# A four-layer graph network on one core: layer 1 with finished edge scores stored in its first pass, and the two sums of a group set apart

## The chip, the cores and the metric

One core of one Trainium2 chip runs the whole program. The metric is the device time of one execution in microseconds (us); a time of the kernel is the median of several runs.

## The reference

Four graph layers run one after the other over 6250 nodes and 206250 edges (self loops among them), each followed by a residual addition and a layer norm. Layers 1 and 3, which the change touches, come to this:

```python
# layer 1, attention with 4 heads of 32 channels
xp = (feats @ W_src.T).reshape(n, H, C)
e = leaky_relu(a_src[src] + a_dst[dst], 0.2)     # a_* = sum(xp * att_*, -1)
m = segment_max(e, dst, n)
ex = exp(e - m[dst])
alpha = ex / (segment_sum(ex, dst, n)[dst] + 1e-16)
out = segment_sum(alpha[:, :, None] * xp[src], dst, n) + feats @ W_res.T + bias
# layer 3, an edge network: h of every edge, normalized over the edges, relu, summed by row
h = relu(batch_norm(concat([x[row], x[col], edge_attr]) @ W1 + b1))
out = segment_sum(h @ W2 + b2, row, n) / (counts + 1) + x
```

## The kernel before

The edges are sorted once by destination and once by source into chunks of 128, so that two chunks (a pair) belong to one tile of 128 nodes. Four chunks make a group; there are 428 groups. Each pass over the edges is a loop over groups with rings of four slots. A gather of a node table is done by GpSimd, one indirect DMA for a chunk. A sum into a node tile is a product with a hot matrix (L1259: iota compared with the node number, one row for an edge), added to the accumulator by VectorE, a pair at a time, at an address that is loaded from a map of tile numbers (`load_tiles`, L840 on TensorE, L1105 on VectorE).

The order on each engine is written out by `pipeline` (L332): a list of stages with leads, such as `(hot_of, 3)`: at the step for group g the stage runs for group g + 3. An engine takes its instructions in the order of that list, and a wait holds up what stands behind it. Semaphore counts are computed by `when`.

Layer 1 has two passes. In the first (L1a) GpSimd gathers the rows `xp` with the source's four scores (L647), TensorE turns the hot matrix in bf16 (L903) and spreads the scores over the partitions (L979, float32), VectorE takes the maximum of each pair against the turned matrix (L1397) and raises the maximum of the tile (L1415), and ScalarE copies the turned matrix (L753) and stores the gathered rows in order of edges (L786). In the second (L1b) SyncE loads these rows (L528) and the records (L522), VectorE makes the hot matrix in float32 (L1259), TensorE turns it (L905), ScalarE copies it (L753), TensorE multiplies it with the scores and maxima of the destination (`score_edges`, L990), VectorE finishes the arguments in three small operations (L1444, L1447, L1450), ScalarE takes the exponential (L794), VectorE weights the rows (L1456), TensorE multiplies the rows with the hot matrix (`scatter_hot`, L892) and VectorE adds the two sums of the group, one behind the other (L1278).

The last pass of layer 3 (L3b) loads the hidden rows, makes the hot matrix (L1555), takes the maximum with a floor (L1589), multiplies (L1086) and adds the two sums of the group (L1599).

Three lists set the order of the work around the change:

```python
# L994, TensorE in L1b
pipeline(pe, [(score_edges, 2), (turn_hot(p1b), 3), (scatter_hot(p1b, ROW, p1b.weighted), 1)])
# L1458, VectorE in L1b
pipeline(dve, [(weight_rows, 1), (hot_of(p1b, stD, free_when_summed(p1b)), 3),
               (add_sums(p1b, mapD, ROW), 0), (edge_args, 2)])
# L1600, VectorE in L3b: hot matrix (lead 3), floor (2), both sums (0)
```

## Time and profile before

| what | value |
|---|---|
| median of 3 runs | 14692.91 us (14686.6 to 14693.44) |
| the profiled execution | 14663.32 us, its span 14661.5 us |
| busy share: PE, DVE, ACT, POOL | 65%, 52%, 25%, 57% |
| mean granted TensorE clock | 0.836 of full speed |

PE is TensorE, PEld its weight loads, DVE VectorE, ACT ScalarE, POOL GpSimd, SP SyncE; a q behind a name is the engine's sequencer. A busy share is a mean over stages of unlike limits, so the stages are read one by one: which engine has no idle time there, and what ends the idle time of the others. In a timeline row the time in brackets is how long the engine stood idle before the instruction, and what ended that.

### The profile page before, as it was taken

What the parts mean: (1) busy time and instruction counts of PE and PEld (TensorE: products, weight loads), DVE (VectorE), ACT (ScalarE), POOL (GpSimd) and SP (SyncE); (2) the same over time, 40 slices, a digit from 0 to 9 for tenths busy, and PEclk for the clock granted to TensorE, in tenths of its full rate; (3) what the DMA queues carried; (4) which work ended last, traced back from release to release, by engine and by line L of the source; (5) the groups of instructions that cost most, each with busy time, mean ns of one, the idle gap of its engine ahead of it and who ended that gap; (6) DMA issues with size and microseconds to landing.
All of it is one profiled execution on the core that took longest, in us unless ns stands there. A gap on an engine that the chain in (4) does not pass through costs nothing. (4 is left out here: it accounts for less than half of the span.)

```text
span 14661.5 us, 245031 instructions
## 1 busy us (share of the span) xinstructions
PE 9561.5 (65%) x57136; PEld 7507.0 (51%) x57137; DVE 7608.6 (52%) x21736; ACT 3603.6 (25%) x9953; POOL 8352.7 (57%) x8474
## 2 busy tenths in 40 slices
PE   3661006777777768888878885777777677777665
PEld 2330005666665657777767773444445444444454
DVE  7771003333336767777767775444444322222698
ACT  2000002222220021111112223777776222222000
POOL 4777777777771037777730002777775577777200
PEclk7665555555558989999999998999999999999997
DMA  3222001222226734444454441222223233333653
GB/s 105 94 105 76 7 7 48 56 56 56 57 56 144 168 72 109 109 109 109 109 88 91 90 90 36 53 53 53 53 54 40 83 105 105 105 105 105 124 149 95
DMA packets 1757927, 1219.70 MB, mean 83 GB/s; under 512 B 1066438, under 2 KB 1449660, under 8 KB 1753276
## 3 DMA queue, kind: packets, MB, share of 16 engines
q0 software_dynamic: 270720, 462.07, 13.8%
q1 hardware_dynamic: 1131788, 407.61, 12.6%
q10 hardware_dynamic: 355376, 349.53, 7.0%
q8 instruction: 17, 0.28, 0.0%
q14 instruction: 26, 0.21, 0.0%
HBM read 723.11 MB, written 487.81 MB: 83 GB/s over the span
## 5 line engine op out<-in xcount | busy, mean ns | idle before, releaser
L647 POOL DMA_INDIRECT gathered<-y_table,staged_src x1712 | 1716.2, 1002 | 2052.3 <-DMA staged_src<-rec_by_src 1523.5
L647 POOL DMA_INDIRECT gathered<-xp_table,staged_dst x1712 | 1627.2, 950 | 1386.2 <-issue 1273.3
L667 POOL DMA_INDIRECT gathered<-q_table,staged_rounds x1712 | 1683.5, 983 | 721.1 <-issue 603.5
L628 POOL DMA_INDIRECT rows_by_dst<-gathered,staged_src x1712 | 1701.2, 994 | 535.7 <-issue 484.5
L618 POOL DMA_INDIRECT rec_by_src<-staged_nat x1612 | 1606.0, 996 | 636.6 <-issue 476.7
L979 PE MATMUL bank<-ident,gathered 128*128 128x128 f32 x13696 | 1669.3, 281 | 404.1 <-DMA gathered<-xp_table,staged_dst 393.8
L979 PEld LDWEIGHTS bank<-ident,gathered 128*128 128x128 f32 x13696 | 1591.5, 194 | 470.9 <-issue 403.5
L1014 PE MATMUL bank<-wide,gathered 128*128 128x384 f32 x3424 | 1314.7, 507 | 718.5 <-DMA gathered<-y_table,staged_src 264.6
L807 ACT ACTIVATE wide<-hot,staged_src 128x128 f32<-128x128 f32 x5136 | 1591.1, 388 | 692.8 <-PE bank L1014 594.3
L1397 DVE CUSTOM_DVE_ANT_0 wide<-bank,hotT 128x256 f32<-128x256 f32 x3424 | 1247.7, 421 | 574.2 <-PE bank L979 341.7
L753 ACT ACTIVATE hotT<-bank 128x512 f32<-128x512 bf16 (+1 forms) x856 | 511.2, 597 | 2952.7 <-DVE chunk_max L1397 1798.2
L1292 DVE TENSOR_TENSOR region<-iota,staged_src 128x200 bf16<-128x200 f32 x428 | 158.3, 370 | 2072.9 <-DMA staged_src<-rec_by_src 2071.1
L1505 DVE TENSOR_TENSOR region<-region,bank 128x512 f32 x856 | 588.3, 687 | 1145.6 <-PE bank L1019 1145.4
L1565 DVE TENSOR_TENSOR wide<-bank,gathered 128x512 f32<-128x512 f32 x428 | 295.9, 691 | 1655.2 <-PE bank L1065 820.8
L1014 PEld LDWEIGHTS bank<-wide,gathered 128*128 128x128 f32 x3424 | 594.2, 194 | 1028.0 <-DVE region L1505 601.9
L913 PE MATMUL bank<-ident,hot 128*128 128x128 bf16 x1712 | 267.6, 312 | 1265.8 <-DVE hot L1294 1265.5
L1071 PE MATMUL bank<-sq,ones 128*128 128x512 f32 x856 | 491.3, 656 | 636.7 <-ACT sq L830 636.7
L927 PE MATMUL bank<-region,hotT 128*128 x3424 | 882.9, 440 | 2.9
L913 PEld LDWEIGHTS bank<-ident,hot 128*128 128x128 bf16 x1712 | 195.9, 144 | 1324.5 <-issue 1068.3
L927 PEld LDWEIGHTS bank<-region,hotT 128*128 128x128 f32 x3424 | 768.5, 329 | 13.3 <-issue 2.1
L923 PE MATMUL bank<-kind_table,region 100*128 100x8 f32 x1712 | 436.5, 366 | 447.7 <-ACT region L763 446.5
L923 PEld LDWEIGHTS bank<-kind_table,region 100*128 100x128 f32 x1712 | 396.5, 322 | 536.8 <-ACT region L763 392.1
(277 smaller groups left out, 17739.7 us busy)
## 6 DMA issues: line engine op xcount, KB each, us to landing
xp_edges<-gathered ACTq DMA_DIRECT2D x428, 264.0 KB, 2.1
gathered<-xp_edges SPq DMA_DIRECT2D x428, 264.0 KB, 2.8
region<-rows_by_dst SPq DMA_DIRECT2D x428, 262.0 KB, 3.1
rows_by_dst<-region ACTq DMA_DIRECT2D x28, 3930.0 KB
hidden<-wide ACTq DMA_DIRECT2D x428, 256.0 KB, 2.1
wide<-hidden SPq DMA_DIRECT2D x216, 256.0 KB, 2.8
gathered<-hidden SPq DMA_DIRECT2D x212, 256.0 KB, 3.1
rows_by_dst<-gathered,staged_src POOLq DMA_INDIRECT x1712
```

The lines of the kernel that those rows point to most:

```text
L618: pool.indirect_dma_start(out=recS_dram, out_offset=offset(stN[:, q, u, SREC:NREC].bitcast(I32)), in_=stN[:, q, u, 0:SREC], in_offset=None ...
L628: pool.indirect_dma_start(out=rows_dram, in_=G[:, q, u, 0:XROW], in_offset=None, out_offset=offset(stS[:, q, u, DST_POS:DST_POS + 1].bitca ...
L647: pool.indirect_dma_start(out=G[:, q, u, 0:width], out_offset=None, in_=table, in_offset=offset(st[:, q, u, 0:1].bitcast(I32))).then_inc(s ...
L667: pool.indirect_dma_start(out=G[:, q, u, 0:FEAT], out_offset=None, in_=q_table, in_offset=offset(stM[:, h, q, u, 0:1].bitcast(I32))).then_ ...
L753: act.activation(hotT[:, q % 2].rearrange("p u n -> p (u n)"), turned16[q % 2] if ps is p1a else banks[4 + q % 2], ACT.Copy, scale=scale, ...
L807: ins = act.activation(wide[:, u, b, :], hot[:, q, u, :], ACT.Copy, scale=stS[:, q, u, 4 + b:5 + b])
L923: pe.matmul(banks[2 + q % 2][:, j * PAIR * BASES:(j + 1) * PAIR * BASES], kindT[:, q % 2, j * P:(j + 1) * P], kind_table[0:KINDS, :], star ...
L927: ins = pe.matmul(banks[q % 2][:, u * P:(u + 1) * P], hotT[:, q % 2, u, :], X[:, ds(tiles[u // PAIR], 1), :], start=True, stop=True)
L979: ins = pe.matmul(banks[2 * j + h // 2][:, at_:at_ + P], score.to_broadcast([P, P]), ident, start=True, stop=True)
L1014: ins = pe.matmul(to[:, 0:wide_bases], G[:, q, u, 0:FEAT], wide[:, u, 0:BASES - 1].rearrange("p b n -> p (b n)"), start=first, stop=final)
L1397: ins = dve.tensor_tensor_reduce(out=wide[:, h, 2 * j:2 * j + 2, :], in0=banks[2 * j + h // 2][:, at_:at_ + PAIR_EDGES] .rearrange("p (u n ...
L1505: dve.tensor_tensor(to, to, banks[2 * (q % 2) + j].unsqueeze(1), ALU.add).then_inc(p2.added, 1)
```

## The change

In L1a the destination's scores are now added to the source's and passed through the leaky relu before the rows are stored: ScalarE makes a second, plain copy of the turned hot matrix (`plain_hotT`), TensorE multiplies it with the score table (`score_dst`), VectorE sums, adds and applies the slope (`edge_scores`), and the store waits for that. The float32 score table is held as three bf16 pieces (`split_scores`), so that these products run in bf16; VectorE adds the pieces. Tile numbers for TensorE are loaded eight at a time, for four groups. The staging of records in L1a waits for the gather instead of the store.

In L1b only the maximum is still fetched, in three bf16 pieces, with one load of four tile numbers for two groups. The hot matrix is made and turned in bf16 and cast to float32 by ScalarE (`cast_hot`) for the sums. The leads are new: records are staged four groups ahead, the hot matrix is made six groups ahead and turned four ahead, the edge arguments three, the weighting two, and the two sums of a group stand on either side of the next hot matrix; VectorE's tile numbers are loaded behind the weighting. In L3b the two sums of a group are set apart in the same way.

```diff
...
+SPLIT = 3
+PIECES = SPLIT * HEADS
+att3_at = LAYERS + BASES * RELS
+att3 = region[:, att3_at:att3_at + BUCKETS * PIECES].bitcast(BF16).rearrange(
+    "p (t s k h) -> p t s k h", s=2, k=SPLIT, h=HEADS)
...
-e_lrelu = sb("e_lrelu", [P, 2, GROUP, HEADS])
...
+plain16 = sq.rearrange("p q u n -> p (q u n)").bitcast(BF16)[:, 0:2 * GROUP * P].rearrange(
+    "p (q u n) -> p q u n", q=2, u=GROUP)
+flat16 = wide.rearrange("p q u n -> p (q u n)").bitcast(BF16)[:, 0:RING * GROUP * P].rearrange(
+    "p (q u n) -> p q u n", q=RING, u=GROUP)
...
+s_plain = sem("l1a_plain_turned")
+s_score = sem("l1a_scores_of_edges")
+s_edge = sem("l1a_edge_steps")
+s_cast = sem("l1b_hot_cast")
...
+presets += [(p1b.turned, RING), (s_cast, RING), (s_plain, 2), (s_score, 2)]
...
+                elif ps is p1a:
+                    if q == 0:
+                        sp.wait_ge(s_gathered[q], 64 * i)
+                        sp.wait_ge(ps.hot, when(i, q, -3))
+                    else:
+                        sp.wait_ge(ps.hot, when(i, q, -2 if q == RING - 1 else -3))
+                        sp.wait_ge(s_gathered[q], 64 * i)
...
-                if ps is p1a:
-                    sp.wait_ge(s_rows_stored[q], 16 * i + 16)
-                elif ps is p2:
+                if ps is p2:
...
-        pipeline(sp, [(stage, 0)] + ([(also, 0)] if also is not None else []))
+        pipeline(sp, [(stage, RING), (also, 0)] if also is not None else [(stage, 0)])
...
     def load_rows(i, q):
...
-    def copy_hotT(ps, scale=1.0, bias=0.0):
-        def f(i, q):
-            act.wait_ge(ps.turned, when(i, q, 1 if ps is p1b else 5))
-            if ps is p1a:
-                act.wait_ge(p1a.weighted, 8 * i + (2 * q + 2))
-            elif ps is p1b:
-                act.wait_ge(ps.spread, when(i, q, 1))
-            else:
-                act.wait_ge(ps.summed, when(i, q, 3))
-            act.activation(hotT[:, q % 2].rearrange("p u n -> p (u n)"),
-                           turned16[q % 2] if ps is p1a else banks[4 + q % 2], ACT.Copy,
-                           scale=scale, bias=bias).then_inc(ps.hotT, 1)
-        return f
+    def plain_hotT(i, q):
+        act.wait_ge(p1a.turned, when(i, q, 5))
+        act.wait_ge(s_score, when(i, q, 1))
+        act.activation(plain16[:, q % 2].rearrange("p u n -> p (u n)"), turned16[q % 2], ACT.Copy
+                       ).then_inc(s_plain, 1)
+    def absent_hotT(i, q):
+        act.wait_ge(p1a.weighted, 8 * i + (2 * q + 2))
+        act.activation(hotT[:, q % 2].rearrange("p u n -> p (u n)"), turned16[q % 2], ACT.Copy,
+                       scale=ABSENT, bias=-ABSENT).then_inc(p1a.hotT, 1)
+    def cast_hot(i, q):
+        act.wait_ge(p1b.hot, when(i, q, 1))
+        act.wait_ge(p1b.summed, when(i, q, 1))
+        act.activation(hot[:, q], flat16[:, q], ACT.Copy).then_inc(s_cast, 1)
+    def copy_hotT(i, q):
+        act.wait_ge(p1b.turned, when(i, q, 5))
+        act.wait_ge(p1b.spread, when(i, q, 1))
+        act.activation(plain16[:, q % 2].rearrange("p u n -> p (u n)"), turned16[q % 2], ACT.Copy
+                       ).then_inc(p1b.hotT, 1)
...
     def turn_back(i, q):
...
     def store_rows(i, q):
...
-        act.wait_ge(s_gathered[q], p1a.gathered(i))
+        act.wait_ge(s_edge, 12 * i + (3 * q + 3))
...
-    pipeline(act, [(store_rows, 1), (copy_hotT(p1a, ABSENT, -ABSENT), 2)])
+    pipeline(act, [(plain_hotT, 2), (absent_hotT, 2), (store_rows, 0)])
...
-    pipeline(act, [(copy_hotT(p1b), 3), (exponentials, 2)])
+    pipeline(act, [(copy_hotT, 3), (exponentials, 2), (cast_hot, 3)])
...
     def scatter_hot(ps, width, ready=None):
...
         def f(i, q):
-            pe.wait_ge(ps.hot, when(i, q, 1))
+            pe.wait_ge(s_cast, when(i, q, 5))
...
             for u in range(GROUP):
-                if ps is p1a:
-                    ins = pe.transpose(turned16[q % 2][:, u * P:(u + 1) * P], hot16[:, q, u, :], ident16)
-                else:
-                    ins = pe.transpose(banks[4 + q % 2][:, u * P:(u + 1) * P], hot[:, q, u, :], ident)
+                ins = pe.transpose(turned16[q % 2][:, u * P:(u + 1) * P],
+                                   (hot16 if ps is p1a else flat16)[:, q, u, :], ident16)
...
+    tiles_ahead = {}
+    def pick_pieces(i, q, side, done, ahead):
+        if q % ahead == 0:
+            _, tiles_ahead[done] = nc.values_load_multi_w_load_instructions(
+                mapD[0:1, ds(8 * i + 2 * q, PAIRS_OF_GROUP * ahead)], engines=[mybir.EngineType.PE], min_val=0,
+                max_val=BUCKETS - 1, skip_runtime_bounds_check_because="the maps hold tiles")
+        tiles = tiles_ahead[done][q % ahead * PAIRS_OF_GROUP:]
+        for u in range(GROUP):
+            ins = pe.matmul(banks[6 + q % 2][:, PIECES * u:PIECES * (u + 1)], plain16[:, q % 2, u, :],
+                            att3[:, ds(tiles[u // PAIR], 1), side].rearrange("p t k h -> p (t k h)"),
+                            start=True, stop=True)
+        ins.then_inc(done, 1)
...
     def turn_src(i, q):
...
-    pipeline(pe, [(turn_hot(p1a), 2), (spread_scores, 0)])
+    def score_dst(i, q):
+        pe.wait_ge(s_plain, when(i, q, 3))
+        if not (isinstance(i, int) and i == 0 and q < 2):
+            pe.wait_ge(s_edge, 12 * i + (3 * q - 5))
+        pick_pieces(i, q, 0, s_score, RING)
+    pipeline(pe, [(turn_hot(p1a), 2), (score_dst, 0), (spread_scores, 0)])
...
     def score_edges(i, q):
...
         pe.wait_ge(p1b.used, when(i, q, 1))
-        tiles = load_tiles(mapD, i, q)
-        for u in range(GROUP):
-            ins = pe.matmul(banks[6 + q % 2][:, 2 * HEADS * u:2 * HEADS * (u + 1)], hotT[:, q % 2, u, :],
-                            att[:, ds(tiles[u // PAIR], 1), 0:2 * HEADS], start=True, stop=True)
-        ins.then_inc(p1b.spread, 1)
+        pick_pieces(i, q, 1, p1b.spread, 2)
     pe.wait_ge(s_selfexp, 2)
-    pipeline(pe, [(score_edges, 2), (turn_hot(p1b), 3), (scatter_hot(p1b, ROW, p1b.weighted), 1)])
+    pipeline(pe, [(score_edges, 2), (scatter_hot(p1b, ROW, p1b.weighted), 0), (turn_hot(p1b), 4)])
...
         def f(i, q):
...
-            dve.tensor_tensor((hot16 if ps is p1a else hot)[:, q], iota4,
+            dve.tensor_tensor((hot16 if ps is p1a else flat16 if ps is p1b else hot)[:, q], iota4,
...
+    def split_scores(side, part):
+        rest = part
+        for k in range(SPLIT):
+            piece = att3[:, :, side, k, :]
+            then(dve.tensor_copy(piece, rest))
+            if k < SPLIT - 1:
+                then(dve.tensor_tensor(selfw2, rest, piece, ALU.subtract))
+                rest = selfw2
+    split_scores(0, att[:, :, 0:HEADS])
+    def sum_pieces(q):
+        return banks[6 + q % 2][:, 0:GROUP * PIECES].rearrange("p (u k h) -> p u h k", u=GROUP, k=SPLIT)
+    def edge_scores(i, q):
+        dve.wait_ge(s_score, when(i, q, 3))
+        dve.tensor_reduce(e_sum[:, q % 2], sum_pieces(q), AX_X, ALU.add).then_inc(s_edge, 1)
+        dve.wait_ge(s_edge, 12 * i + (3 * q + 1))
+        dve.tensor_tensor(e_arg[:, q % 2], e_sum[:, q % 2], G[:, q, :, FEAT:ROW], ALU.add).then_inc(s_edge, 1)
+        dve.wait_ge(s_edge, 12 * i + (3 * q + 2))
+        dve.scalar_tensor_tensor(out=G[:, q, :, FEAT:ROW], in0=e_arg[:, q % 2], scalar=0.2, in1=e_arg[:, q % 2],
+                                 op0=ALU.mult, op1=ALU.max).then_inc(s_edge, 1)
     def max_of_pair(j):
         def f(i, q):
...
     pipeline(dve, [(hot_of(p1a, stD, free_when_turned(p1a)), 4), (max_of_pair(0), 1), (raise_max(0), 0),
-                   (max_of_pair(1), 1), (raise_max(1), 0)])
+                   (max_of_pair(1), 1), (edge_scores, 1), (raise_max(1), 0)])
...
+    split_scores(1, a_max)
...
-        sc = banks[6 + q % 2][:, 0:GROUP * 2 * HEADS].rearrange("p (u k) -> p u k", u=GROUP)
-        dve.tensor_tensor(e_sum[:, q % 2], G[:, q, :, FEAT:ROW],
-                          sc[:, :, 0:HEADS], ALU.add).then_inc(p1b.scaled, 1)
-        dve.wait_ge(p1b.scaled, 8 * i + (2 * q + 1))
-        dve.scalar_tensor_tensor(out=e_lrelu[:, q % 2], in0=e_sum[:, q % 2], scalar=0.2,
-                                 in1=e_sum[:, q % 2], op0=ALU.mult, op1=ALU.max).then_inc(p1b.scaled, 1)
-        dve.wait_ge(p1b.scaled, 8 * i + (2 * q + 2))
-        dve.tensor_tensor(e_arg[:, q % 2], e_lrelu[:, q % 2], sc[:, :, HEADS:2 * HEADS], ALU.subtract
+        dve.tensor_reduce(e_sum[:, q % 2], sum_pieces(q), AX_X, ALU.add).then_inc(p1b.scaled, 1)
+        dve.wait_ge(p1b.scaled, when(i, q, 1))
+        dve.tensor_tensor(e_arg[:, q % 2], G[:, q, :, FEAT:ROW], e_sum[:, q % 2], ALU.subtract
...
     def weight_rows(i, q):
...
-    pipeline(dve, [(weight_rows, 1), (hot_of(p1b, stD, free_when_summed(p1b)), 3),
-                   (add_sums(p1b, mapD, ROW), 0), (edge_args, 2)])
+    def free_when_cast(i, q):
+        dve.wait_ge(p1b.turned, when(i, q, 1))
+        dve.wait_ge(s_cast, when(i, q, 1))
+    def add_rows_of(j):
+        def f(i, q):
+            if j == 0:
+                tiles_now[1] = load_tiles(mapD, i, q)
+                dve.wait_ge(p1b.summed, when(i, q, 5))
+            dve.wait_ge(p1b.added, 8 * i + (2 * q + j + 8))
+            to = acc[:, ds(tiles_now[1][j], 1), 0:ROW]
+            dve.tensor_tensor(to, to, pair_out(q, j, ROW).unsqueeze(1), ALU.add).then_inc(p1b.added, 1)
+        return f
+    pipeline(dve, [(edge_args, 3), (weight_rows, 2), (add_rows_of(0), 0),
+                   (hot_of(p1b, stD, free_when_cast), 6), (add_rows_of(1), 0)])
...
-    def add_hidden(i, r):
-        tiles = load_tiles(mapS, 2 * i + r // RING, r % RING)
-        dve.wait_ge(p3b.summed, wave(i, r, 5))
-        for j in range(PAIRS_OF_GROUP):
+    tiles_of = {}
+    def add_hidden(j):
+        def f(i, r):
+            if j == 0:
+                tiles_of[0] = load_tiles(mapS, 2 * i + r // RING, r % RING)
+                dve.wait_ge(p3b.summed, wave(i, r, 5))
...
-            to = acc[:, ds(tiles[j], 1), 0:FEAT]
+            to = acc[:, ds(tiles_of[0][j], 1), 0:FEAT]
             dve.tensor_tensor(to, to, pair_out(r % RING, j, FEAT).unsqueeze(1), ALU.add).then_inc(p3b.added, 1)
-    pipeline(dve, [(hot_of_round(p3b, hot, ROUNDS_OF, lambda i, r: dve.wait_ge(p3b.summed, wave(i, r, 1))), 3),
-                   (floor_hidden, 2), (add_hidden, 0)], ring=WAVE)
+        return f
+    pipeline(dve, [(add_hidden(0), 0),
+                   (hot_of_round(p3b, hot, ROUNDS_OF, lambda i, r: dve.wait_ge(p3b.summed, wave(i, r, 1))), 3),
+                   (add_hidden(1), 0), (floor_hidden, 2)], ring=WAVE)
```


## Rows read from the trace of the kernel before

**Rows 1.** Stretches: layer 0, L1a, L1b, L3b; busy us (instructions) by engine, clock, DMA.

```profile
2250.00:4250.00 2000.00, 1414.70 (x6916) 1272.59 (x6917) 771.04 (x2307) 588.28 (x1535) 1520.10 (x1530) 0.50 0.23 56
5600.00:7200.00 1600.00, 1306.63 (x11500) 1252.98 (x11499) 1179.06 (x6070) 190.54 (x319) 1211.28 (x1277) 0.99 0.46 109
7700.00:8700.00 1000.00, 806.52 (x6597) 743.74 (x6596) 746.03 (x2308) 231.14 (x660) 0.00 (x0) 1.00 0.44 90
13800.00:14400.00 600.00, 386.10 (x2566) 325.64 (x2565) 545.84 (x1283) 0.00 (x0) 0.00 (x0) 0.97 0.51 149
```

**Rows 2.** Timeline in L1a: start us, us, engine, line, operation, count [idle before <-releaser].

```profile
6501.48 0.94 POOL L647 DMA_INDIRECT gathered<-xp_table,staged_dst  x1 [0.31 <-issue]
...
6502.78 0.39 PE L903 MATMUL bank<-ident,hot 128*128 128x128 bf16 x4
...
6504.12 3.83 PE L979 MATMUL bank<-ident,gathered 128*128 128x128 f32 x32 [0.95 <-DMA gathered<-xp_table,staged_dst]
...
6504.52 0.16 DVE L1415 TENSOR_TENSOR att<-att,chunk_max 128x4 f32 x1
6504.60 0.68 DVE L1259 TENSOR_TENSOR hot<-iota,staged_dst 128x512 bf16<-128x512 f32 x1
...
6506.35 0.42 DVE L1397 CUSTOM_DVE_ANT_0 wide<-bank,hotT 128x256 f32<-128x256 f32 x1 [1.07 <-PE bank L979]
```

**Rows 3.** DMA issues in L1a: count, size, median us to landing.

```profile
xp_edges<-gathered ACTq DMA_DIRECT2D x319, 264.0 KB, 2.1
```

**Rows 4.** Timeline in L1b, all engines, one period.

```profile
8200.72 0.69 DVE L1456 TENSOR_TENSOR gathered<-gathered 128x512 f32<-128x512 f32 x1 [0.55 <-ACT gathered L794]
...
8201.40 1.05 PE L990 MATMUL bank<-att,hotT 128*128 x8 [0.55 <-issue]
...
8202.31 0.64 PE L905 MATMUL bank<-ident,hot 128*128 128x128 f32 x4
8202.40 0.29 DVE L1278 TENSOR_TENSOR region<-region,bank 128x132 f32 x1 [0.15 <-DVE region L1278]
8202.67 0.17 DVE L1444 TENSOR_TENSOR e_sum<-gathered,bank 128x16 f32<-128x16 f32 x1
...
8202.78 1.07 PE L892 MATMUL bank<-gathered,hot 128*128 128x132 f32 x8
8202.87 0.17 DVE L1447 SCALAR_TENSOR_TENSOR e_lrelu<-e_sum 128x16 f32<-128x16 f32 x1
...
8204.40 1.05 PE L990 MATMUL bank<-att,hotT 128*128 x8 [0.55 <-issue]
```

**Rows 5.** Line L528, the load of rows in L1b: time to landing.

```profile
DMA to landing us min/median/max: 2.6/2.8/3.7
```

**Rows 6.** Timeline at the end of L1b, VectorE.

```profile
8828.23 0.69 DVE L1456 TENSOR_TENSOR gathered<-gathered 128x512 f32<-128x512 f32 x1 [0.46 <-ACT gathered L794]
...
8829.00 0.29 DVE L1278 TENSOR_TENSOR region<-region,bank 128x132 f32 x1
```

**Rows 7.** Line L841, loads of tile numbers on TensorE: count, ns min/median/max, first and last.

```profile
L841 PEldq TENSOR_LOAD <-map_dst x428: 517/521/532, 7531.2 to 8828.1; - x143
```

**Rows 8.** Timeline in L3b, VectorE.

```profile
14101.72 0.28 DVE L1599 TENSOR_TENSOR region<-region,bank 128x128 f32 x1
14102.15 0.29 DVE L1599 TENSOR_TENSOR region<-region,bank 128x128 f32 x1 [0.15 <-DVE region L1599]
14102.35 0.68 DVE L1555 TENSOR_TENSOR hot<-iota,staged_rounds 128x512 f32<-128x512 f32 x1
...
14102.95 0.69 DVE L1589 TENSOR_TENSOR gathered<-gathered,row_gamma 128x512 f32<-128x512 f32 x1
...
14103.56 0.28 DVE L1599 TENSOR_TENSOR region<-region,bank 128x128 f32 x1
```

**Rows 9.** Line L1191, a reduction of 128x400: count, ns min/median/max, first and last.

```profile
L1191 DVE TENSOR_REDUCE pos_f<-sq x403: 569/570/571, 142.4 to 1170.5; 128x8 f32<-128x400 f32 x135
```

## Prediction

> **What bounds the kernel now.** I read four views in this order: the stretches by stage, then for each of the three touched stages its timeline, then the landing times and the register loads.
>
> The stretches give the period of a group of four chunks (428 groups in each stage). The first pass of layer 1 (L1a) shows 1277 indirect gathers, four to a group, in 1600 us: 5.01 us a group [rows 1]. The second pass (L1b) shows 2308 VectorE instructions, seven to a group, in 1000 us: 3.03 us. The last pass of layer 3 (L3b) shows 1283, four to a group, in 600 us: 1.87 us. The edits lie in these three, so only these are worked out.
>
> L1a is bound by GpSimd. Each gather takes 0.94 us with 0.31 us of "issue" ahead of it [rows 2]; four make 5.0 us, the period. TensorE waits 0.95 us for a gather to land and VectorE waits 1.07 us for TensorE [rows 2]; over the stretch they are busy 4.09 and 3.69 us of each 5.01 [rows 1].
>
> L1b is bound by a loop through three engines, although VectorE is busy for only 2.26 us of 3.03 [rows 1]. TensorE scores a group at 8201.40, turns the next at 8202.31, ScalarE copies the turned bank, and only then are two tile numbers loaded and the next scoring starts, at 8204.40 [rows 4]: 0.91 + 2.09 = 3.00 us, the steady period. A load of two numbers takes 0.52 us [rows 7] and lies partly bare as the 0.55 us of "issue" ahead of the scoring [rows 4]. VectorE pays beside it: the weighting waits 0.55 us for the exponential, and the second sum 0.15 us for the first [rows 4].
>
> L3b is bound by VectorE: 0.91 of the stretch is busy [rows 1], and the one idle piece is the same 0.15 us between two sums [rows 8].
>
> **L1a, part by part.** Added on VectorE per group: a reduction of 48 elements to 16 and two operations on 16. A reduction of 400 takes 0.57 us [rows 9] and an operation on 16 takes 0.17 [rows 4]; between these, 48 elements give 0.20 (bounds 0.17 and 0.57). A dependent one starts 0.03 us after the end of the one ahead of it (e_sum, then e_lrelu [rows 4]), so that is 0.23 + 0.20 + 0.17 = 0.60 us: 3.69 + 0.60 = 4.29 of 5.01. It sits where VectorE waits 1.07 us; if that cover were gone, it would cost 0.60. Added on TensorE: four bf16 products of 12 columns. The nearest rows are four bf16 transposes, 0.39 us [rows 2], and from above eight float32 products, 1.05 us [rows 4]; I take 0.39, as the stationary is the same bf16 tile: 4.09 + 0.39 = 4.48; the upper bound makes 5.14. The load of eight tile numbers once in four groups is bounded by 0.52 us (one load) and 2.08 (four of them): 0.13 to 0.52 a group if nothing hides it; it is hidden, as the 3.83 us of products queued ahead are longer. Added on ScalarE: one copy like the 0.6 us one that is now all its work in 5.01 us [rows 1]. A gain is excluded, since GpSimd's own instructions stay. So L1a costs 0, at worst (5.14 - 5.01) x 428 = +56 us.
>
> The store moves: it now waits for the edge scores. Queued behind it on ScalarE are the next group's two copies, which have two groups' time. GpSimd's gather four groups on waits for the store. Today a group lands at 6504.12 [rows 2], some 6.4 us after its first gather began, if its last is the one of 6501.48 (an issue is 1.25 us, three before it 3.75). From landing to the end of its maxima is 5.5 us (the next hot matrix starts 6504.60 + 5.01), scores 0.6, store 2.1 [rows 3]: 6.4 + 5.5 + 0.6 + 2.1 = 14.6 us, against four periods, 20 us. It does not bind. The staging of records on SyncE's queue waits for the gather instead of the store, so it comes earlier.
>
> **L1b.** The turning is moved two groups ahead of the scoring (leads 4 and 2), so copy and load lie behind a whole group of other work; the loop of 3.00 us is opened. What is late next is the larger of three periods.
>
> (a) VectorE in its new order, start to start: reduction 0.23; subtraction 0.10 (a small operation leads an independent next one by 0.08, L1415 to L1259 [rows 2]; upper bound 0.20); weighting to first sum 0.77, because the tile load now stands right behind the weighting: at the end of the pass, where no hot matrix lies between, the sum started 0.77 after the weighting [rows 6] (0.61 if the load were quite hidden, as from the floor to the sum [rows 8]); first sum to hot matrix 0.20 and hot matrix to second sum 0.61, as such neighbours stand in L3b [rows 8]; second sum to the next small operation 0.27 [rows 4]. Sum 2.18; with the two lower values 2.00. Gone are the 0.55 us for the exponential (edge arguments now lead the weighting by a group), the 0.15 us, and one operation of 16.
>
> (b) The loop of the row buffers: the second sum of a group releases the scatter two groups on, 1.07 us of products [rows 4]; this releases the load of the rows four groups on, 2.8 us to landing [rows 5]; VectorE's reduction waits for that. Three hand-overs at 0.1 are an estimate from the 0.03 and 0.15 us within VectorE [rows 4]. The loop closes over two periods: (1.07 + 2.8 + 0.3) / 2 = 2.09; with the longest landing, 3.7 [rows 5], 2.54. Queued behind that wait on VectorE is the rest of the group, and TensorE's scatter waits for its weighting.
>
> (c) TensorE: scatter 1.07, transposes and scores in bf16 0.39 each (0.64 and 1.05 before [rows 4]), 1.85; if half a load were bare, 2.1. ScalarE: 0.6 + 0.2 + 0.6 for the added cast to float32, 1.4; the scatter now waits for that cast, but it is made three groups ahead, from a hot matrix that is made six ahead, so nothing is queued behind it.
>
> (a) and (b) lie within 0.1 of each other and both vary, so I add 0.1 to the larger, a choice, and the 0.03 by which the mean exceeds the steady period today: 2.31. That saves (3.03 - 2.31) x 428 = 308 us. Ends: 2.0 (-441) and 2.65 (-163).
>
> **L3b.** Two sums set apart: first sum to hot matrix 0.20, hot matrix to second sum 0.60, second sum to floor 0.20, floor to first sum 0.61 [rows 8], 1.61 us against 1.84 steady. The tile load stands behind the floor, queued while the hot matrix runs. TensorE's scatter now starts behind the floor, takes 1.20 us [rows 1], and is needed 1.61 us later: covered, by 0.3. So 0.23 x 428 = 98 us less; ends 0 and, with the mean of 1.87 for 1.84, 111.
>
> A rule of the Trainium skill speaks against this (VectorE: DVE Perf Modes, section The DRAIN you can't avoid): a semaphore between chained VectorE operations costs nothing extra, the pipeline is emptied anyway. The rows differ: with the wait the second sum starts 0.43 us after the first, and the next operation, without one, 0.20 us after the second [rows 8]. By the rule L3b would save 0; by the rows, 98.
>
> **Once.** Score tables are split in five steps twice. The first lies beside the tables' store. The second (200 elements a step, an estimate of 0.3 us each from the 0.17 for 16 and 0.57 for 400 [rows 4, 9]) and deeper pipelines that fill: +5 us.
>
> **Sum.** -308 - 98 + 0 + 5 = -401 us. The profiled execution took 14663.3 us (span 14661.5), so 14262; the median of the runs stands 29.6 us above it, 14692.9: the forecast for the median is 14292.
>
> **The rivals.**
> 1. The row buffers bind in L1b (loop b with slower landings, since the same bytes now move in three quarters of the time). For: its 2.09 is next to VectorE's 2.18. Against: the transfer share of 0.44 [rows 1] would rise to 0.58 only. At 2.6 us: (2.6 - 3.03) x 428 = -184, with L3b and the rest -277, 14416.
> 2. Setting the sums apart gives nothing: an operation starts late whether or not a semaphore is between. The 0.23 us then stays in L3b, and in L1b likewise, 2.54: -210 + 5, 14488. Against it are the starts in [rows 8]. (This is the rule of the Trainium skill's page above.)
> 3. L1a turns TensorE-bound, because scores cost their upper bound: 14292 + 56 = 14348. Against: 0.95 us of waiting today.
> 4. Slower than before: TensorE falls to its lower clock in L1b. In the layer-0 stage it is granted 0.50, the 1.2 GHz level, at 0.71 busy [rows 1]. Shorter bf16 work could do the same here. At half the clock (c) doubles to 3.7 us, (3.7 - 3.03) x 428 = +287 in L1b, with L3b and the rest +194: 14887. It decides as soon as (c) passes 3.25 us. Against: L3b keeps 0.97 with TensorE busy 0.64, and L1b would be busy 1.85/2.31 = 0.80.
> 5. It doesn't do what it says (the loop in L1b stays closed): then only L3b is left, 14600.
>
> **How the numbers follow.** Chances: forecast 0.62, rival 1 0.17, rival 2 0.06, rival 3 0.07, rival 4 0.04, rival 5 0.04. The range leaves rivals 2, 4 and 5 out (0.14 together): below, L1b at 2.1 and L3b at its best, 14292 - 90 - 13, 14190; above, rival 1 with some of rival 3, 14440. Faster by over 0.2% (29 us, about what a measurement of this kernel can tell from no change): 0.94; within 0.2%: 0.02; slower: 0.04.
>
> **What would show it.** L1a: 1277 gathers in 1600 us as now, and TensorE still waiting for gathers. L1b: some 433 groups in 1000 us, no "issue" ahead of the scoring, no wait of the weighting for the exponential; if (b) binds, the reduction's idle time is put down to the load of the rows. L3b: 1.64 us a group and no wait of one sum for the other. Wrong if L1a's gathers wait for stores, or if the sums do not start 0.2 us ahead of what follows them.

## The result, and the profile after

The changed kernel takes 14329.06 us in the median of four runs (14320.71 to 14338.72), the kernel before 14691.67 beside it. The ratio is 0.9754, with a 95% interval of 0.9743 to 0.9766: 363 us faster. The forecast was 14292, with 14190 to 14440 as its range. The profiled execution took 14320.7 us (span 14318.9).

Three stretches answer to [rows 1]. The columns are the stretch, its length, busy us (and instructions) of PE, PEld, DVE, ACT and POOL, the granted clock of TensorE, the share of the DMA engines and GB/s:

```profile
5600.00:7200.00 1600.00, 1338.75 (x12653) 1293.67 (x12652) 1367.40 (x6966) 377.48 (x633) 1213.96 (x1266) 0.99 0.44 108
7750.00:8250.00 500.00, 360.21 (x3389) 319.20 (x3389) 443.40 (x1273) 281.73 (x635) 0.00 (x0) 0.95 0.55 116
13500.00:14000.00 500.00, 343.96 (x2438) 294.74 (x2438) 493.52 (x1221) 0.00 (x0) 0.00 (x0) 1.00 0.57 170
```

- The first pass of layer 1 (L1a) has 1266 gathers in 1600 us, 11 fewer than before: 5.06 us a group of four, not 5.01.
- The second pass (L1b) has six VectorE instructions to a group now: 1273 / 6 = 212 groups in 500 us, 2.36 us a group (3.03 before). VectorE is busy 0.89 of it.
- The last pass of layer 3 (L3b) still has four: 1221 / 4 = 305 in 500 us, 1.64 us a group (1.87 before), VectorE busy 0.99.

The lengths of these stages between like events of the two traces (first to last event of the profiled executions):

| stage, from what to what | before, us | after, us | difference | forecast |
|---|---|---|---|---|
| L1a, first gather to last | 2168.8 | 2189.1 | +20 | 0 |
| last gather to first exponential of L1b | 33.7 | 31.9 | -2 | +5 |
| L1b, first exponential to last | 1295.5 | 1006.8 | -289 | -308 |
| L3b, first sum to last | 798.3 | 700.7 | -98 | -98 |
| untouched: scatter of layer 0 | 2226.2 | 2235.0 | +9 | |
| untouched: the two gather passes behind L1b | 4497.1 | 4502.1 | +5 | |

The span of the profiled executions fell by 342.6 us, the median by 363: the profiled execution lay 28 us below the median before the change (14663.3 against 14691.7) and 8 us below it after (14320.7 against 14329.1).

VectorE in L1b, one period of its timeline (start us, us, engine, line, operation [idle before <-releaser]), answers to [rows 4] and [rows 6]:

```profile
8001.37 0.21 DVE L1507 TENSOR_REDUCE e_sum<-bank 128x16 f32<-128x48 f32 x1
8001.61 0.17 DVE L1509 TENSOR_TENSOR e_arg<-gathered,e_sum 128x16 f32<-128x16 f32 x1
8001.70 0.68 DVE L1515 TENSOR_TENSOR gathered<-gathered 128x512 f32<-128x512 f32 x1
8002.56 0.29 DVE L1527 TENSOR_TENSOR region<-region,bank 128x132 f32 x1 [0.17 <-PE bank L919]
8002.87 0.69 DVE L1300 TENSOR_TENSOR wide<-iota,staged_dst 128x512 bf16<-128x512 f32 x1
8003.48 0.28 DVE L1527 TENSOR_TENSOR region<-region,bank 128x132 f32 x1
8003.68 0.20 DVE L1507 TENSOR_REDUCE e_sum<-bank 128x16 f32<-128x48 f32 x1
```

Start to start: 0.24, 0.09, 0.86, 0.31, 0.61, 0.20, in all 2.31 us. Over all 296 periods from 7750 to 8450 us the means of these six steps are 0.24, 0.09, 0.85, 0.26, 0.61 and 0.32, in all 2.36. VectorE runs through its order almost without a stop. The waits of L1b, 7750 to 8450 us (engine, what waits <- for what: us in total, times, longest):

```profile
PE bank L944 <- issue: 59.3, 129, 0.6
DVE region L1527 <- issue: 30.0, 167, 0.2
DVE region L1527 <- PE bank L919: 9.6, 56, 0.2
DVE e_sum L1507 <- PE bank L944: 9.4, 25, 0.6
DVE e_sum L1507 <- DMA gathered<-xp_edges: 0.2, 1, 0.2
```

The first sums (L1527) wait up to 0.17 us, by "issue" in 167 of some 297 groups: the load of tile numbers that stands behind the weighting. Where the releaser named is TensorE's product, it is the same load: in the period shown the products of the group that is summed had ended at 8000.35, 2.2 us ahead of the sum, while the load of its tile numbers ran from 8001.73 to 8002.23 and ended 0.33 us ahead of it. So it is in the whole stretch: where a first sum waits, its products ended 1.7 us or more ahead of it and the load 0.25 to 0.33 us. The reduction (L1507) waits for scores in 25 groups, and for loaded rows once, for 0.2 us. TensorE's scoring (L944) has "issue" in 129 groups, at most in every other one: the load of four numbers.

VectorE in L3b answers to [rows 8]:

```profile
13700.22 0.28 DVE L1673 TENSOR_TENSOR region<-region,bank 128x128 f32 x1
13700.42 0.69 DVE L1660 TENSOR_TENSOR gathered<-gathered,row_gamma 128x512 f32<-128x512 f32 x1
13701.02 0.29 DVE L1673 TENSOR_TENSOR region<-region,bank 128x128 f32 x1
13701.23 0.69 DVE L1626 TENSOR_TENSOR hot<-iota,staged_rounds 128x512 f32<-128x512 f32 x1
13701.83 0.28 DVE L1673 TENSOR_TENSOR region<-region,bank 128x128 f32 x1
```

No sum waits for a sum; each neighbour follows at 0.20 or 0.60 us, and a group takes 1.61.

In L1a the gathers themselves became longer. One line of the program, all its instructions: count, ns of one at min/median/max, first and last start. First the kernel before:

```profile
L647 POOL DMA_INDIRECT gathered<-xp_table,staged_dst x1712: 938/945/1427, 5332.7 to 7500.5; - x191
```

After:

```profile
L666 POOL DMA_INDIRECT gathered<-xp_table,staged_dst x1712: 942/947/1463, 5345.0 to 7533.1; - x191
```

The median is the same; the sums, in the page's costliest groups, are 1627.2 us before and 1642.6 after, and the idle time ahead of them 1386.2 and 1393.7. So 15 of some 20 us are gathers that last longer; the other 5 lie in a few gaps between gathers of up to 10 us in the last 100 us of the pass, which the kernel before has too (20 us above the usual gap there, 25 here) and which stay open. Where a gather lasted longer:

```profile
5502.73 0.69 DVE L1300 TENSOR_TENSOR hot<-iota,staged_dst 128x512 bf16<-128x512 f32 x1 [0.49 <-issue]
5502.79 1.45 POOL L666 DMA_INDIRECT gathered<-xp_table,staged_dst  x1 [0.31 <-issue]
...
5504.54 0.95 POOL L666 DMA_INDIRECT gathered<-xp_table,staged_dst  x1 [0.30 <-issue]
```

The one-hot of VectorE starts 0.06 us ahead of the gather, and the gather takes 1.45 us instead of 0.95. This was in no part of the forecast, and several experiments go after it.

### The profile page after: what moved, and what is told of

Its sections match the earlier page's. It is cut to its first block and busy times, and to the rows that moved or that the text cites. A ratio compares the mean times of both kernels' runs of the same rounds, so it can differ in the third digit from the quotient of the medians.

```text
span 14318.9 us, 249677 instructions
## 1 busy us (share of the span) xinstructions
PE 9268.5 (65%) x57136; PEld 7240.2 (51%) x57137; DVE 7773.9 (54%) x22602; ACT 4129.5 (29%) x10809; POOL 8380.1 (59%) x8474
## 5 line engine op out<-in xcount | busy, mean ns | idle before, releaser
L666 POOL DMA_INDIRECT gathered<-xp_table,staged_dst x1712 | 1642.6, 959 | 1393.7 <-issue 1288.2
L1460 DVE CUSTOM_DVE_ANT_0 wide<-bank,hotT 128x256 f32<-128x256 f32 x3424 | 1246.9, 420 | 231.3 <-PE bank L1019 223.2
L1333 DVE TENSOR_TENSOR region<-iota,staged_src 128x200 bf16<-128x200 f32 x428 | 158.2, 370 | 2084.1 <-DMA staged_src<-rec_by_src 2080.7
L1576 DVE TENSOR_TENSOR region<-region,bank 128x512 f32 x856 | 588.9, 688 | 1142.2 <-PE bank L1060 1141.5
L845 ACT ACTIVATE hotT<-bank 128x512 f32<-128x512 f32 x428 | 255.6, 597 | 1692.1 <-PE bank L1093 1692.1
L919 PE MATMUL bank<-gathered,hot 128*128 128x132 f32 x3424 | 544.9, 307 | 195.0 <-DVE region L1527 191.3
```

The lines of the kernel that those rows point to most:

```text
L666: pool.indirect_dma_start(out=G[:, q, u, 0:width], out_offset=None, in_=table, in_offset=offset(st[:, q, u, 0:1].bitcast(I32))).then_inc(s ...
L919: ins = pe.matmul(pair_out(q, u // PAIR, width), hot[:, q, u, :], G[:, q, u, 0:width], start=(u % PAIR == 0), stop=(u % PAIR == PAIR - 1))
L1460: ins = dve.tensor_tensor_reduce(out=wide[:, h, 2 * j:2 * j + 2, :], in0=banks[2 * j + h // 2][:, at_:at_ + PAIR_EDGES] .rearrange("p (u n ...
L1576: dve.tensor_tensor(to, to, banks[2 * (q % 2) + j].unsqueeze(1), ALU.add).then_inc(p2.added, 1)
```

## The experiments

Chips differ: the kernel before took 14635 to 14753 us in the runs below. So totals are compared as ratios to the kernel before on the same chip (the changed kernel: 0.9754), and stages by their traces.

### L3b: the sums together again

```diff
-            pipeline(dve, [(add_hidden(0), 0), (hot_of_round(p3b, ...), 3),
-                           (add_hidden(1), 0), (floor_hidden, 2)], ring=WAVE)
+            pipeline(dve, [(hot_of_round(p3b, ...), 3), (floor_hidden, 2), (add_hidden, 0)], ring=WAVE)
```

> The last pass of the hidden rows has its old VectorE order back: one-hot, floor, then both sums of a group one behind the other; layer 1 stays as changed. Theory (a sum that waits for the sum ahead of it starts 0.2 us later, and work between the two fills that time): that pass goes back from 1.64 to about 1.87 us a group, 0.23 us x 428 = 98 us, so 14329 + 98 = about 14427 us, with the lost time in front of the second sum. Rival (such a wait costs nothing extra; the saving seen in that pass came from the layer-1 edits ahead of it): the time stays at 14329 us within 20.

Measured: 14427.67 us, a ratio of 0.9834 (0.9818 to 0.9851), so 0.0080 or about 117 us above the changed kernel. The pass took 804.4 us instead of 700.7, 104 us more. VectorE's timeline there:

```profile
13801.56 0.28 DVE L1670 TENSOR_TENSOR region<-region,bank 128x128 f32 x1
13801.99 0.29 DVE L1670 TENSOR_TENSOR region<-region,bank 128x128 f32 x1 [0.15 <-DVE region L1670]
13802.19 0.69 DVE L1626 TENSOR_TENSOR hot<-iota,staged_rounds 128x512 f32<-128x512 f32 x1
```

A sum that waits for the sum ahead of it starts 0.43 us after it; the one-hot, which does not wait, 0.20 us after the second. That 0.23 us in each of 428 groups is the whole saving in L3b. The rule of the Trainium skill (VectorE: DVE Perf Modes, section The DRAIN you can't avoid) that a semaphore between chained operations costs nothing extra, measured there on copies, does not hold for these sums, and 14329 by that rule is refuted.

### L1b: the sums together

```diff
-            pipeline(dve, [(edge_args, 3), (weight_rows, 2), (add_rows_of(0), 0),
-                           (hot_of(p1b, ...), 6), (add_rows_of(1), 0)])
+            pipeline(dve, [(edge_args, 3), (weight_rows, 2), (add_rows_of(0), 0), (add_rows_of(1), 0),
+                           (hot_of(p1b, ...), 6)])
```

> In the layer-1 sum pass the two sums of a group stand one behind the other, ahead of the one-hot; the tile numbers still load behind the weighting. Theory: the second sum waits about 0.2 us for the first, which the one-hot hid; 2.36 -> about 2.56 us a group, 0.2 x 428 = 86 us more, 14415 us (40 to 100 more). Rival (a wait between two instructions of one engine is free, or the pass is bound by TensorE or by the row buffers): 14329 us within 20.

Measured: 14380.71 us, ratio 0.9799 (0.9782 to 0.9815), 0.0045 or about 65 us above the changed kernel. The stretch shows 1671 / 6 = 278.5 groups in 700 us, 2.51 us a group against 2.36, which is 67 us in 428 groups:

```profile
7750.00:8450.00 700.00, 519.64 (x4454) 467.70 (x4453) 596.16 (x1671) 355.66 (x836) 0.00 (x0) 0.87 0.52 109
```

Its waits on VectorE:

```profile
DVE region L1527 <- DVE region L1527: 43.6, 278, 0.2
DVE region L1527 <- issue: 29.7, 165, 0.2
```

The wait of one sum for the other is back in every group, 43.6 us, and the load of the tile numbers is as bare as it was. So setting the sums apart is worth about 0.15 us a group in L1b, and the two effects are separate. (L1a was 2212.6 us long here, with the same program: see below.)

### L1b: TensorE turns three groups ahead

```diff
-            pipeline(pe, [(score_edges, 2), (scatter_hot(p1b, ...), 0), (turn_hot(p1b), 4)])
+            pipeline(pe, [(score_edges, 2), (scatter_hot(p1b, ...), 0), (turn_hot(p1b), 3)])
```

> In the layer-1 sum pass TensorE turns the one-hot three groups ahead instead of four; nothing else differs. Theory (the pass was bound by turn -> ScalarE copy -> scoring in TensorE's own order, and the fourth group of lead opened that loop): a period holds score 0.34, product 1.17, turn 0.39, copy 0.60, some 0.3 of gaps and half of the 0.98 us that four tile numbers take to load, about 3.2 us against 2.36, so 0.84 x 428 = 360 us more, 14690 us, with TensorE waiting for the copy. Rival (VectorE's own order is what binds with either lead): 14329 us within 30.

Measured: 15184.48 us, ratio 1.0349: slower than the kernel before, and 500 us beyond what I expected. The stretch:

```profile
7750.00:8450.00 700.00, 460.08 (x2550) 394.86 (x2549) 339.73 (x956) 195.02 (x480) 0.00 (x0) 0.50 0.30 63
```

956 / 6 = 159.3 groups in 700 us, 4.39 us a group. The granted clock is 0.50, the 1.2 GHz level, in the whole pass. Its waits:

```profile
DVE e_sum L1507 <- PE bank L944: 327.1, 159, 2.5
PE bank L944 <- issue: 161.0, 79, 2.1
PE bank L944 <- ACT sq L782: 68.9, 80, 0.9
```

The scoring stands behind ScalarE's copy in one half of the groups and behind the load of four numbers in the other, and VectorE waits for scores in every group. That is the closed loop, but it was sized without the clock. To part the two, the next run fills TensorE's pause.

### The same with TensorE kept busy

```diff
+            filler = banks[3].bitcast(BF16)[:, 0:GROUP * P]
+            def fill(i, q):
+                for u in range(2 * GROUP):
+                    pe.transpose(filler[:, u % GROUP * P:(u % GROUP + 1) * P], flat16[:, q, u % GROUP, :], ident16)
-            pipeline(pe, [(score_edges, 2), (scatter_hot(p1b, ...), 0), (turn_hot(p1b), 3)])
+            pipeline(pe, [(score_edges, 2), (scatter_hot(p1b, ...), 0), (turn_hot(p1b), 3), (fill, 3)])
```

> The sum pass with the one-hot turned three groups ahead (15184 us, 4.39 us a group, granted clock 0.50 in the whole pass) with eight more 128x128 turnings by TensorE behind each turning, into a bank that nobody reads, in the time in which it waits for ScalarE's copy. Theory (of the 2.03 us a group that this lead cost, about 0.84 is the loop of turning, copy, loading and scoring, and 1.19 is the clock, which fell because TensorE stood still for over a microsecond in each group): with TensorE kept busy the clock is at 0.9 or above and a group takes about 3.2 us, 14690 us in all. Rival (the loop costs that much at either clock): the time stays at 15180 us or more.

Measured: 14722.81 us in one run, ratio 1.0060. With work added, it is faster than without:

```profile
7750.00:8450.00 700.00, 496.74 (x4939) 433.20 (x4937) 437.25 (x1233) 250.09 (x616) 0.00 (x0) 0.91 0.37 80
```

The clock is at 0.91, and 1233 / 6 = 205.5 groups make 3.41 us a group. So of the 2.03 us that the shorter lead cost, 1.05 is the loop and 0.98 the clock: 449 and 419 us over the pass, and the ratios say 448 and 425. The parting is rough, from one run each: the clock is 0.95 in the changed kernel, and the loop was expected at 3.2 and measured 3.41. The fourth group of lead in the change therefore does two things: it opens the loop, and it keeps TensorE at its upper clock.

### L1b: the tile numbers behind the one-hot

```diff
-            pipeline(dve, [(edge_args, 3), (weight_rows, 2), (add_rows_of(0), 0),
-                           (hot_of(p1b, ...), 6), (add_rows_of(1), 0)])
+            pipeline(dve, [(weight_rows, 1), (hot_of(p1b, ...), 6), (add_rows_of(0), 0),
+                           (edge_args, 3), (add_rows_of(1), 0)])
```

> In the layer-1 sum pass VectorE's order becomes weighting (one group ahead), one-hot, first sum, reduction and subtraction, second sum. So the tile numbers load behind 1.3 us of weighting and one-hot instead of 0.68 us of weighting, and the subtraction has the first sum between it and no dependent. Theory (VectorE's order is the bound and the load is bare for 0.17 us of each group, the reduction chain for the rest): 2.36 -> about 2.15 us a group, 0.21 x 428 = 90 us less, 14239 us (14200 to 14290). Rival (the row buffers or TensorE are the bound, which this order does not help): 14329 us or up to 60 more, with VectorE waiting for loaded rows or for the products.

Measured: 14226.46 us, ratio 0.9696 (0.9680 to 0.9713), 0.0058 or 85 us better than the changed kernel.

```profile
7750.00:8450.00 700.00, 521.92 (x5175) 460.27 (x5176) 664.71 (x1945) 400.47 (x972) 0.00 (x0) 0.99 0.61 127
```

1945 / 6 = 324.2 groups, 2.16 us a group, 85 us less over the pass. VectorE is busy 0.95, and one wait of it is left in 700 us, for rows:

```profile
DVE e_sum L1507 <- DMA gathered<-xp_edges: 0.2, 1, 0.2
```

So in the changed kernel VectorE's order was the bound of L1b, not the row buffers, not TensorE: a better order alone gave 0.20 us a group, and the same transfers went through at 0.61 of the DMA engines instead of 0.55.

### L1b: rows loaded one group later

```diff
-                sp.wait_ge(p1b.summed, when(i, q, 1))
+                sp.wait_ge(p1b.summed, when(i, q, 2))
```

> In the layer-1 sum pass the load of a group's rows waits for the products of the group before it and one more than in the changed kernel, so that the loop of a row buffer (products 1.17, landing 2.8, 0.3 of hand-overs) closes over one group instead of two. Theory (my forecast: over two groups this loop allows 2.09 us a group, so it lay 0.2 us under the bound): about 4.2 us a group, 1.8 x 428 = 780 us more, 15100 us, with VectorE waiting for loaded rows; more, if TensorE's clock falls in the longer pauses (products 2.1 us: 5.1 us a group, 15500). Rival (the rows land far earlier than they are needed): 14329 us within 30.

Measured: 14901.63 us in one run, ratio 1.0169, 0.0415 or 608 us above the changed kernel; 3.74 us a group. Its waits on VectorE:

```profile
DVE e_sum L1507 <- DMA gathered<-xp_edges: 251.4, 173, 3.0
DVE region L1527 <- issue: 21.8, 123, 0.2
```

VectorE waits for rows in 173 of 187 groups, so this loop is real and one group away. But both numbers that I gave were too long: at the clock that it had (0.55, products 2.1 us) I had 5.1, and it is 3.74. I had closed the loop over one group. Followed by the waits, it is: products of a group, load of rows, reduction, VectorE's way from reduction to second sum (2.0 to 2.1 us in the period above), which releases the products two groups on. That is (2.1 + 2.8 + 0.3 + 2.1) / 2 = 3.65 here, and in the changed kernel, closed over three groups, (1.17 + 2.8 + 0.3 + 2.1) / 3 = 2.12. My forecast's 2.09 was near that by chance: it left out VectorE's way and divided by two. The corrected form was worked out behind the run and was not tested with another lead.

### L1a: without the score work

```diff
+                act.wait_ge(p1a.turned, when(i, q, 5))
...
-                act.wait_ge(s_edge, 12 * i + (3 * q + 3))
+                act.wait_ge(s_gathered[q], p1a.gathered(i))
-            pipeline(act, [(plain_hotT, 2), (absent_hotT, 2), (store_rows, 0)])
+            pipeline(act, [(absent_hotT, 2), (store_rows, 0)])
-            pipeline(pe, [(turn_hot(p1a), 2), (score_dst, 0), (spread_scores, 0)])
+            pipeline(pe, [(turn_hot(p1a), 2), (spread_scores, 0)])
-                           (max_of_pair(1), 1), (edge_scores, 1), (raise_max(1), 0)])
+                           (max_of_pair(1), 1), (raise_max(1), 0)])
```

> The changed kernel with the score work of the first pass left out: no plain copy, no products with the score pieces, no reduction, subtraction and maximum, and the rows are stored as soon as they have landed, as before. So the edge scores stored with the rows are not finished, and this part of the computation is left out. My forecast counted the score work in that pass at nothing, hidden behind GpSimd's gathers; the five runs with it so far have 2189 to 2213 us from the first gather to the last, before had 2169. Theory (the work moves VectorE's one-hot to other moments, and a gather that starts while the one-hot runs is held until it ends): without the work the pass goes back to 2169 us within 6, with some 20 gathers longer than 1.4 us from start to start instead of 61 to 117, and the whole to about 14305 us. Rival (the pass grew by chance or by what was moved around it): it stays at 2185 or more.

Measured: L1a took 2171.2 us, gathers 1627.6 us in all, as before the change; 29 of them are over 1.4 us from start to start. The whole took 14282.65 us in one run, on a chip where the kernel before takes 14635; the ratio of 0.9759 is no better than the changed kernel's: L1b took 1026.6 us in that execution, at a clock of 0.91 to 0.92 instead of 0.93 to 0.95, which took the 18 us back. Why the clock differed there is open. For L1a the theory holds: the score work costs some 20 us, and 15 of them lie in the gathers.

### L1a: tile numbers for two groups at a time

```diff
-                pick_pieces(i, q, 0, s_score, RING)
+                pick_pieces(i, q, 0, s_score, 2)
```

> The changed kernel, but in the first pass TensorE loads the tile numbers of two groups at a time (four numbers) instead of four groups (eight). In the changed kernel the load of eight, about 2 us, stands bare in front of one in four scorings. Theory (TensorE has slack there, the gathers are held by the one-hot): the first pass stays within 2185 to 2215 us and the whole at 14329 us within 25. Rival (the bare load is what lengthens the pass): it goes back to about 2170 us, the whole to about 14310.

Measured: 14280.58 us in one run, ratio 0.9758: no difference in the whole. L1a took 2177.7 us, between the two expectations, and the gathers 1627.7 us in all: with four numbers they are not held longer than before the change. The 9 us by which the pass is still longer than before lie in the gaps at its end (28 us above the usual gap, against 20). TensorE's waits, 5600 to 7200 us, in the changed kernel:

```profile
PE bank L1019 <- DMA gathered<-xp_table,staged_dst: 180.1, 197, 2.1
PE bank L944 <- issue: 66.0, 78, 1.8
```

and here:

```profile
PE bank L1019 <- DMA gathered<-xp_table,staged_dst: 258.7, 295, 2.2
PE bank L944 <- issue: 6.2, 12, 0.9
```

The loads of tile numbers on TensorE in the changed kernel, 107 of eight in L1a and 214 of four in L1b (count, ns min/median/max, first and last start):

```profile
L939 PEldq TENSOR_LOAD <-map_dst x321: 983/988/2302, 5346.9 to 8568.5; - x161
```

So neither theory had it alone. The load of eight stands partly bare in one of four groups (78 times, up to 1.8 us), because it starts late: at its start 1.57 us of products and turnings are left in the median, not the 3.83 that stand ahead of it in the list, and it takes 2.06. A load of four starts with 1.42 us left and takes 0.99. TensorE had the time for the bare part, but it throws VectorE's one-hot out of its place between the gathers, and there it holds them. The trace shows this by the place in the ring of four groups: of 53 one-hots that held a gather beyond 1.1 us in the changed kernel, 41 stand in two neighbouring places of the four; with four numbers 14 of 24 stand in these two, and before the change 8 of 16.

### The changed kernel once more

> The changed kernel once more, unaltered, beside the other runs of this chip, since chips differ by some 0.3% on the kernel before. All theories: 0.9754 of the time of before within 0.0015. The first pass: 2185 to 2215 us if the gathers held by the one-hot and TensorE's bare load of eight numbers are what lengthens it; 2170 to 2180 if its length only differs from chip to chip.

Measured: 14297.97 us, ratio 0.9757 (0.9740 to 0.9773); L1a 2186.9 us. In all eight executions with eight numbers and this one-hot L1a took 2187 to 2213 us, 2191 among them on the chip that gave 2171 without the score work and 2178 with four numbers. So its growth is no difference of chips. All 1712 gathers of this run, by how long before or behind a gather's start the one-hot started:

| one-hot starts, us, against the gather | gathers | mean length, us |
|---|---|---|
| no one-hot beside the gather | 1175 | 0.944 |
| 0.7 to 0.5 ahead | 65 | 0.97 |
| 0.5 to 0.4 ahead | 28 | 1.05 |
| 0.4 to 0.3 ahead | 29 | 1.16 |
| 0.3 to 0.1 ahead | 13 | 1.32 |
| 0.1 to 0.04 ahead | 19 | 1.44 |
| 0.04 to 0.0 ahead | 8 | 0.943 |
| behind, while the gather runs | 375 | 0.944 |

A gather that starts while the one-hot runs is held until it ends: each of the 97 gathers longer than 1.0 us ends 0.81 to 0.85 us after the end of the one-hot, which here makes 0.5 us at most. A gather that starts ahead of the one-hot, or less than 0.04 us behind its start, is not touched.

### L1a: the one-hot in four instructions with one number per partition

On top of the order with the tile numbers behind the one-hot:

```diff
-                    dve.tensor_tensor(hot16[:, q], iota4, st[:, q, :, 1:2].to_broadcast([P, GROUP, P]), ALU.is_equal)
+                    for u in range(GROUP):
+                        ins = dve.tensor_scalar(hot16[:, q, u, :], iota16, st[:, q, u, 1:2], None, ALU.is_equal)
...
```

> On top of the order with the tile numbers behind the one-hot (14226 us): the first pass's one-hot is made by four instructions of 128x128 that compare a bf16 row with one number per partition, instead of one of 128x512 with two input tensors. Theory (a gather that starts while VectorE runs the 0.69 us one-hot with its two inputs from SBUF is held to its end, up to 0.5 us): no gather's own time above 1.1 us any more, the first pass 2155 to 2170 us instead of 2193, the whole about 14195 us. Rival (it is VectorE's fuller schedule or TensorE, not that instruction): gathers above 1.1 us remain as many, the pass stays at 2185 to 2200 and the whole at 14226.

Measured: 14193.22 us, ratio 0.9696 (0.9680 to 0.9712), the same as without it. The gathers:

```profile
L666 POOL DMA_INDIRECT gathered<-xp_table,staged_dst x1712: 938/944/1012, 5328.4 to 7535.9; - x191
```

None is over 1.012 us any more, though the four instructions take 0.74 us together, longer than the one: the long holds are gone, and with them 26 us (1643.5 to 1617.2 us in all). But the pass is 2208.4 us long, 15 more than without this edit. GpSimd's waits in L1a, 5400 to 7400 us:

```profile
POOL gathered L666 <- issue: 463.3, 1418, 2.0
POOL gathered L666 <- DMA xp_edges<-gathered: 50.6, 131, 1.8
```

In this stretch of the kernel before and of the changed kernel none of these was over 0.31 us; here they reach 2.0. My reading is that, as soon as the gathers ran freely, the bare load of eight numbers became what they waited for. The next run, which loads four, bears this out. The mechanism was right, the time that it gives was not.

This run changes two things at once, the inputs and the length of the instruction. The changed kernel's own trace parts them, since its four passes with gathers or scatters hold other VectorE instructions. Here are all gathers and scatters that start at least 0.05 us behind the start of such an instruction and at least 0.12 us before its end:

| VectorE instruction | tensors it reads from SBUF | its length, us | gathers | mean, us | longest, us |
|---|---|---|---|---|---|
| one-hot, L1a (L1300) | two | 0.69 | 112 | 1.15 | 1.46 |
| scaled one-hot, second gather pass (L1581) | two | 0.69 | 353 | 1.19 | 1.45 |
| sum of two tables, third gather pass (L1606) | two | 6.69 | 1 | 6.18 | 6.18 |
| small one-hot, scatter (L1333) | two | 0.37 | 63 | 1.05 | 1.14 |
| sum of accumulator and PSUM bank (L1576) | one | 0.69 | 313 | 0.946 | 0.957 |
| maximum of a pair, L1a (L1460) | one | 0.42 | 781 | 0.946 | 0.957 |
| reduction in the scatter (L1341) | one | 0.68 | 164 | 0.960 | 0.967 |

So the length doesn't decide whether an instruction holds a gather: one that reads one tensor from SBUF holds nothing at 0.69 us, one that reads two does at 0.37. The length sets for how long: until the instruction ends, 5.2 us in the longest case. The four short instructions hold too, each to its own end: in this run a gather of more than 1.0 us ends 0.82 us after the one under which it started, as under the long one-hot. But each is over after 0.28 us in the mean, which leaves 0.07 us at most. So it is their shortness that helps; whether four short comparisons of two tensors would do as well was not run.

The Trainium skill has the rule for the holds (SBUF — State Buffer, section Who interferes with whom): a VectorE instruction with two SBUF inputs contends with a GpSimd instruction that reads SBUF. The one-hot has two tensors from SBUF as inputs, and the gather reads its record numbers from there. The trace agrees, by the rows with one and with two tensors above.

### All passes with gathers

The last order, four numbers in L1a, and this one-hot in the scatter of layer 0 and in the two gather passes behind L1b as well:

```diff
...
+            def hot_by_scalar(to, ids):
+                for u in range(GROUP):
+                    ins = dve.tensor_scalar(to[:, u, :], iota16, ids[:, u], None, ALU.is_equal)
+                return ins
...
```

> The order with the tile numbers behind the one-hot (0.9696 of before), TensorE's load of four numbers in the first pass, and the one-hot made by four instructions with a number per partition in every pass in which GpSimd gathers or scatters: the scatter of layer 0, the first pass of layer 1, and the two gather passes behind it. Theory (in each of them gathers that start under the one-hot are held; with eight numbers loaded, TensorE was the next bound in the first pass): gathers above 1.1 us gone in all four; the first pass 2150 to 2165 us, the second gather pass 2165 to 2190 instead of 2250, the third 2180 to 2210 instead of 2230 to 2245, the scatter some 40 us less; together about 200 us less than 0.9696 of before, 0.955 to 0.960. Rival (TensorE or VectorE is the next bound in those passes, as the first pass showed with eight numbers): holds go, waits of GpSimd come in their place, 0.967 to 0.972.

Measured: 14093.7 us, ratio 0.9618 (0.9602 to 0.9634). L1a 2162.7 us, now shorter than before the change; the scatter 2180.9 (2224.6 in the unaltered kernel on this chip), the third gather pass 2184.4 (2240.7). The second gather pass stayed at 2245.7 (2254.3), and there a hold is left:

```profile
9599.69 0.68 DVE L1587 TENSOR_TENSOR sq<-hot,staged_src 128x512 f32<-128x512 f32 x1
9599.78 1.41 POOL L666 DMA_INDIRECT gathered<-y_table,staged_src  x1 [0.30 <-issue]
```

The instruction is another one with two inputs, the scaled one-hot. It was the main one there all along: in the changed kernel 353 gathers of that pass start under it and 29 under the one-hot.

In L1a 10 gaps between gathers are over 0.35 us, as in the changed kernel, against 71 in the run before. As L1a differs from that run only in the load of four, this supports that the load of eight was what the gathers waited for.

### The scaled one-hot too

```diff
-                dve.tensor_tensor(sq[:, q % 2], hot[:, q], stS[:, q, :, SREC - 1:SREC].to_broadcast([P, GROUP, P]), ALU.mult)
+                for u in range(GROUP):
+                    ins = dve.tensor_scalar(sq[:, q % 2, u, :], iota16, stS[:, q, u, 1:2], stS[:, q, u, SREC - 1:SREC],
+                                            ALU.is_equal, ALU.mult)
```

> On top of the version with the one-hots by four instructions (0.9618 of before): in the second gather pass, where gathers of up to 1.41 us were left, the scaled one-hot is made the same way, by four instructions that compare with one number and multiply by another, instead of one of 128x512 with two input tensors (0.69 us). Theory (it was this last two-input instruction that held the gathers there): gathers above 1.1 us go from about 260 to under 30 in that pass, the pass from 2246 to 2160 to 2180 us, the whole to 0.956 to 0.958 of before. Rival (the gathers of that pass are held by something else): the pass stays at 2240 to 2255 and the whole at 0.962.

Measured: 14148.13 us on a chip where the kernel before takes 14752.87, ratio 0.9592 (0.9576 to 0.9608). The pass took 2175.1 us, 71 less, and its gathers:

```profile
L666 POOL DMA_INDIRECT gathered<-y_table,staged_src x1712: 940/944/1071, 8732.0 to 10906.2; - x191
```

No gather is over 1.071 us. The scatter of layer 0, which this edit does not touch, took 106 us longer in this execution than in the one ahead; GpSimd waited 146 us there in gaps of over 0.35 us (17 us in the run ahead), which is open. Without the 106 us the whole would have been near 0.952, so they are enough to explain why it came out above the expected 0.958. Of all versions this one has the lowest ratio, 0.041 below the kernel before and 0.016 below the changed one; its interval touches that of the version without the edit.

## Why the prediction was right, and where it missed

1. **What bounds L1b.** Right: the loop of turning, copy, load and scoring was opened by the longer lead, and VectorE's order is next. With one group less of lead the loop is back, at 3.41 us; with a better VectorE order the pass falls to 2.16.
2. **The size of L1b.** 2.31 us forecast, 2.36 measured: 289 us instead of 308. By the means of 296 periods, reduction, subtraction and hot matrix to second sum came within 0.01 us. Mis-sized were weighting to first sum, taken at 0.77 from [rows 6] and measured 0.85, because the load of tile numbers is bare in most groups; first sum to hot matrix, 0.26 for 0.20; and second sum to reduction, 0.32 for 0.27 (0.20 in the period shown, up to 0.87 where the reduction waits for scores). So the order takes 2.36 where I summed 2.18; the 0.13 that I added, 0.1 of it by choice, covered most of that.
3. **The loop of the row buffers.** Its number, 2.09, was near (2.12 by the corrected form, itself untested), its structure was wrong: it closes over three groups and contains VectorE's way from the reduction to the second sum. Rival 1, which rested on it, did not come: rows were waited for once in 700 us, at a DMA share of 0.55 (0.58 forecast), and landed in 2.7 us in the median (2.8 in [rows 5]).
4. **L3b.** Right in mechanism and size: 0.23 us a group, 98 us, and the run that undid it gave 104 back. Rival 2, by which the wait costs nothing, is refuted in both passes.
5. **L1a.** This step failed. I counted 0 (at worst 56) because GpSimd bounds the pass and everything added has cover in time. In time nearly all of it had cover: TensorE still waits for gathers, and no store holds one. But "GpSimd's own instructions stay" was wrong: a gather of 0.95 us becomes one of up to 1.46 where it starts under the one-hot. Before the change the one-hot mostly fell so late or early that the gathers stayed whole (16 of 1712 over 1.1 us, 52 after). The load of eight moved it: with four numbers the gathers are back at 1627.7 us. The pass grew by 20 us, 15 of them in the gathers. Rival 3 looked at TensorE, where the push comes from, but priced its products and not this load, and TensorE did not come to bind the pass.
6. **The load of eight numbers.** I held it hidden behind 3.83 us of products. It is bare in one of four groups, 66 us in 1600, up to 1.8 at a time. What failed is the cover: the load starts when 1.57 us of the queued work are left in the median, and it takes 2.06 in the median (1.92 to 2.30). The bound of 2.08 was thus nearly right, the 3.83 not. Four numbers take 0.99 us, two took 0.52 in [rows 7].
7. **Once.** +5 forecast, -2 measured.
8. **Rival 4, the clock.** It did not come (0.95, TensorE busy 0.72), but the run with one group less of lead shows how near it stood: there the clock went to 0.50, and the kernel was 3.5% slower than before. My price, 3.7 us a group, is that of the changed order at half the clock; the 4.39 measured there have the closed loop in them too, so the price itself was not tested. I took the fall to lie further off than it did: what the rows show is that TensorE paused for up to 2.1 us in a group, and that filling these pauses brought the clock back to 0.91.

By terms, the median came out 37 us above the forecast. The profiled span fell by 342.6 us instead of 401, 58 less: L1a 20, L1b 19, once -7, the untouched stages in the table 14, and 12 in stages that are not listed. Against that stand 21 us of luck: I added the 29.6 us by which the median lay above the profiled execution before the change, and after it only 8.4 lay between the two.

## What to carry over

A sum on VectorE that waits for the sum ahead of it cost 0.15 to 0.23 us here; put other work between them, and put a register load behind the longest stretch of queued work, not behind one instruction. Count as its cover only what is still queued when the load starts (1.57 us here, of 3.83). When a loop is opened by a longer lead, try one step less: it shows whether the lead is also what keeps TensorE's clock up. An engine that "only issues" can still be slowed by its neighbour: compare the longest of its instructions with the median before counting added work as hidden (1.43 us against 0.95 in the kernel before, which was there to see).

## What the runs showed of the hardware

- A gather of GpSimd that starts more than 0.04 us behind the start of a VectorE instruction which reads two tensors from SBUF is held until that ends: it then ends 0.82 us after it. That is 0.5 us at most under a one-hot of 0.69 us, and 5.2 us under a sum of 6.69. One that has started before is not held, nor one under an instruction of 0.69 us that reads one tensor from SBUF and one from PSUM. It costs 15 us of gathers in the L1a of the changed kernel; doing away with the long ones shortened the second gather pass by 71 us, the third by 56 and the scatter of layer 0 by 44. The same one-hot in four instructions with a number per partition holds each gather by 0.07 us at most in L1a, at 0.74 us instead of 0.69.
- TensorE at 0.50 for a whole pass of 1.9 ms, with a pause of up to 0.9 or up to 2.1 us in each group of 4.4, in turn; with eight transposes that nobody reads in those pauses, 0.91, and the pass 416 us shorter (1868.6 to 1452.8).
- A load of tile numbers into TensorE's registers takes 0.52 us for two, 0.99 for four and 1.92 to 2.30 for eight: nothing is won by loading more at once but fewer places where it can stand bare. It starts when 1.4 to 1.6 us of queued work are left in the median of L1a, not when it comes up behind 3.83 us of products, so four numbers are hidden there and eight are not.
